# Key scores of two heads: one 128-row product per chunk, or two 64-row products side by side

## What was changed

For chunks 0 to 7 each head gets products of its own: `kpack` and `qpack` are cut to the 64 rows of the head, the product has 56 columns, and head h writes into bank h of `sT_ps`. The products of the two heads alternate and use different rows of the array and different banks. With a mask, one penalty product of 448 columns per bank stands before all sixteen, as there was one per bank before. Chunks 8 to 11 remain 128-row products of 112 columns in the third bank, whose columns are now laid out by head. `pT` is laid out by head too, so both exponentials and the operand of `weigh` change their access patterns, not their sizes.

```diff
-TB = KCH // SB
+HJ = 8
@@
-        pT = sb("pT", [C, 2, KCH * ROWS])
+        pT = sb("pT", [C, 2, 2, KCH * T])
@@
-                for k in banks:
-                    whole = [j for j in range(k * TB, (k + 1) * TB) if keys_of(j) == KC]
-                    for group in ([j for j in range(k * TB, (k + 1) * TB) if keys_of(j) < KC], whole):
-                        if not group:
-                            continue
-                        j0, m, c0 = group[0], keys_of(group[0]), (group[0] - k * TB) * ROWS
+                if banks[0] == 0:
+                    if masked:
+                        for h in range(2):
+                            pe.matmul(sT_ps[:, h, 0:HJ * T].rearrange("x (j q) -> x j q", q=T), res["identb"][:, :], pen[:, s, 0:HJ, :], start=True, stop=False)
+                    for j in range(HJ):
+                        for h in range(2):
+                            r = slice(h * QW, h * QW + QW)
+                            mm = pe.matmul(sT_ps[:, h, j * T:(j + 1) * T], kpack[r, s, t, j * KC:(j + 1) * KC], qpack[r, s, t, h, 0:T],
+                                           start=not masked, stop=(not masked or j == HJ - 1))
+                else:
+                    for group in ([KCH - 1], list(range(HJ, KCH - 1))):
+                        m = keys_of(group[0])
+                        last_bank = sT_ps[0:m, 2, 0:ROWS * (KCH - HJ)].rearrange("x (h j q) -> x j h q", h=2, q=T)
                         if masked:
-                            pe.matmul(sT_ps[0:m, k, c0:c0 + len(group) * ROWS].rearrange("x (j h q) -> x j h q", h=2, q=T), res["identb"][:, 0:m],
-                                      pen[:, s, j0:j0 + len(group), :].unsqueeze(2).to_broadcast([C, len(group), 2, T]), start=True, stop=False)
+                            pe.matmul(last_bank[:, group[0] - HJ:group[-1] + 1 - HJ, :, :], res["identb"][:, 0:m],
+                                      pen[:, s, group[0]:group[-1] + 1, :].unsqueeze(2).to_broadcast([C, len(group), 2, T]), start=True, stop=False)
                         for j in group:
-                            c = (j - k * TB) * ROWS
-                            mm = pe.matmul(sT_ps[0:m, k, c:c + ROWS].rearrange("x (h q) -> x h q", q=T), kpack[:, s, t, j * KC:j * KC + m], qpack[:, s, t, :, 0:T],
+                            mm = pe.matmul(last_bank[:, j - HJ, :, :], kpack[:, s, t, j * KC:j * KC + m], qpack[:, s, t, :, 0:T],
                                            start=not masked, stop=(not masked or j == group[-1]))
@@
-                    mm = pe.matmul(pv_ps[32 * g:32 * g + 32, (t % HALF) * ROWS:(t % HALF + 1) * ROWS], vx[0:m, s, j, t, :], pT[0:m, t % 2, j * ROWS:(j + 1) * ROWS], start=(j < 4), stop=(j >= KCH - 4))
+                    mm = pe.matmul(pv_ps[32 * g:32 * g + 32, (t % HALF) * ROWS:(t % HALF + 1) * ROWS], vx[0:m, s, j, t, :], pT[0:m, t % 2, :, j * T:(j + 1) * T], start=(j < 4), stop=(j >= KCH - 4))
@@
-                act.activation(pT[:, t % 2, 0:2 * TB * ROWS].rearrange("p (k w) -> p k w", k=2), sT_ps[:, 0:2, 0:TB * ROWS], ACT.Exp).then_inc(p_ready, 1)
+                act.activation(pT[:, t % 2, :, 0:HJ * T], sT_ps[:, 0:2, 0:HJ * T], ACT.Exp).then_inc(p_ready, 1)
                 act.wait_ge(t_done, 2 * n + 2)
-                act.activation(pT[:, t % 2, 2 * TB * ROWS:], sT_ps[:, 2, 0:TB * ROWS], ACT.Exp).then_inc(p_ready, 1)
+                act.activation(pT[:, t % 2, :, HJ * T:], sT_ps[:, 2, 0:ROWS * (KCH - HJ)].rearrange("p (h w) -> p h w", h=2), ACT.Exp).then_inc(p_ready, 1)
```

## The computation

```python
q = query @ qw.T + qb
k = key @ kw.T + kb
v = value @ vw.T + vb
qh, kh, vh = (split(q), split(k), split(v))        # 16 heads of 8 channels
scores = jnp.einsum('bhqd,bhkd->bhqk', qh * scale, kh)
scores = jnp.where(mask[:, None] == 0, jnp.float32(-1000000000.0), scores)   # first layer only
probs = jax.nn.softmax(scores, axis=-1)
out = jnp.einsum('bhqk,bhkd->bhqd', probs, vh)
out = out.transpose(0, 2, 1, 3).reshape(out.shape[0], -1, H * DH)
return out @ ow.T + ob
```

## Baseline

| what | value |
|---|---|
| time, median of 3 | 2383.79 us |
| profiled execution: its own time, its span | 2394.35 us, 2392.6 us |
| PE (matmuls) busy | 2226.8 us (93%), 30996 instructions |
| PEld (weight loads) busy | 1563.2 us (65%) |
| DVE busy | 1527.2 us (64%) |
| ACT busy | 1362.7 us (57%) |
| granted TensorE clock, mean | 0.962 |
| L571, products of `key_scores` | 6144, 549.0 us busy, 213 ns mean |
| L567, penalties | 1024, 284.3 us busy, 306 ns mean |
| second cross attention, 1310 to 2130 us: PE busy | 775.47 of 820 us |

### Profiler output for the unedited kernel

The page is one execution under the profiler, slowest core; times in us unless marked ns, Lnnn a source line. Parts: engine busy times, 40 slices in busy tenths (PEclk is TensorE's granted clock), DMA queues, the critical chain, the costliest instruction groups (busy, mean ns, idle before and its releaser), DMA issues. The chain is left out here.

```text
span 2392.6 us, 77346 instructions
## 1 busy us (share of the span) xinstructions
PE 2226.8 (93%) x30996; PEld 1563.2 (65%) x30996; DVE 1527.2 (64%) x4479; ACT 1362.7 (57%) x2346; POOL 820.6 (34%) x686
## 2 busy tenths in 40 slices
PE   4899999999999999899868799999999999997998
PEld 2577777777767777678744476776777777664554
DVE  3677677676767767467634677777777777763222
ACT  2566666666666666512321476777777677763443
POOL 4555555555555555035400422322222223210000
PEclk8999999999999999989968899999999999998999
DMA  5666555555555655100000555465464554521000
GB/s 147 153 147 142 139 139 139 139 139 139 145 139 146 143 149 145 37 1 0 0 17 31 117 139 122 105 142 119 112 145 109 124 138 105 131 66 71 1 0 15
DMA packets 86930, 247.46 MB, mean 103 GB/s; under 512 B 17488, under 2 KB 19344, under 8 KB 86288
## 3 DMA queue, kind: packets, MB, share of 16 engines
q1 hardware_dynamic: 78032, 197.35, 34.4%
q10 hardware_dynamic: 8640, 46.08, 7.0%
HBM read 91.92 MB, written 0.92 MB: 39 GB/s over the span
## 5 line engine op out<-in xcount | busy, mean ns | idle before, releaser
L826 DVE CUSTOM_DVE_ANT_0 p_scratch<-p_row_ps,p_maskb 128x500 f32<-128x500 f32 x768 | 502.9, 673 | 257.1 <-issue 246.0
L828 DVE TENSOR_REDUCE p_mxp<-p_row_ps 128x1 f32<-128x500 f32 x768 | 496.5, 673 | 185.3 <-PE p_row_ps L548 183.7
L548 PE MATMUL p_row_ps<-p_kpack,p_qpack 128*128 128x500 bf16 x1536 | 547.9, 381 | 38.2 <-DVE p_mxp L828 14.0
L571 PEld LDWEIGHTS p_sT_ps<-p_qpack,p_kpack 128*128 128x128 bf16 (+1 forms) x6144 | 441.0, 100 | 217.2 <-issue 57.3
L571 PE MATMUL p_sT_ps<-p_qpack,p_kpack 128*128 128x112 bf16 (+1 forms) x6144 | 549.0, 213 | 7.9 <-issue 2.6
L712 ACT ACTIVATE p_pT<-p_sT_ps 128x896 f32<-128x896 f32 x512 | 469.5, 917 | 63.6 <-PE p_sT_ps L571 56.0
L457 POOL TENSOR_TENSOR p_kpart<-p_krest,p_zero 128x500 bf16<-128x500 f32 x192 | 196.7, 1024 | 640.1 <-DVE p_krest L851 639.8
L587 PE MATMUL p_pv_ps<-p_pT,p_vx 128*32 128x112 f32 (+1 forms) x12288 | 405.9, 263 | 8.5 <-issue 7.5
L587 PEld LDWEIGHTS p_pv_ps<-p_pT,p_vx 128*32 128x32 f32 (+1 forms) x12288 | 285.9, 109 | 52.2 <-issue 9.8
L567 PE MATMUL p_sT_ps<-p_pen,identb 128*128 128x448 bf16 (+2 forms) x1024 | 284.3, 306 | 3.2 <-ACT p_qpack L744 1.9
L714 ACT ACTIVATE p_pT<-p_sT_ps 128x448 f32<-128x448 f32 x512 | 279.2, 545 | 0.9 <-PE p_sT_ps L571 0.9
(11 more groups left out here) (208 smaller groups left out, 2484.1 us busy)
## 6 DMA issues: line engine op xcount, KB each, us to landing
p_kpack<-p_kpart SPq DMA_DIRECT2D x768, 187.5 KB, 6.4
x_ctxT<-in_ctxT ACTq DMA_DIRECT2D x60, 750.0 KB, 7.8
p_maskb<-in_mask SPq DMA_DIRECT2D x64, 328.1 KB
p_maskT<-in_maskT SPq DMA_DIRECT2D x32, 336.0 KB, 7.0
e_w<-in_w SPq DMA_DIRECT2D x2, 2048.0 KB, 10.9
x_ctxT<-in_ctxT SPq DMA_DIRECT2D x2, 1500.0 KB, 6.2
p_kpack<-p_ones SPq DMA_DIRECT2D x8, 375.0 KB, 5.9
p_qsel<-in_qsel SPq DMA_DIRECT2D x1, 1536.0 KB, 6.9
```

Source lines behind the costliest of these rows:

```text
L548: pe.matmul(row_ps[:, (SB * t + k) % 2, 0:SW], qpack[:, s, t, :, :].rearrange("x h q -> x (h q)"), kpack[:, s, t, k * SW:(k + 1) * SW], st ...
L571: mm = pe.matmul(sT_ps[0:m, k, c:c + ROWS].rearrange("x (h q) -> x h q", q=T), kpack[:, s, t, j * KC:j * KC + m], qpack[:, s, t, :, 0:T], ...
L826: dve.tensor_tensor_reduce(scratch[:, turn, :], bank, maskb[:, s, k * SW:(k + 1) * SW].bitcast(F32), 1.0, -3.0e38, ALU.add, ALU.max, mxp[: ...
L828: dve.tensor_reduce(mxp[:, t, k:k + 1], bank, AX.X, ALU.max).then_inc(s_taken, 1)
```

## Expected

TensorE was taken to bound the kernel; per pass 0.22 us new products plus 0.20 us shape changes minus 0.40 us old products, times 512, gave about +15 us: forecast 2400 us, range 2290 to 2450.

## Timing with the edit

New time over old: 1.0166, so slower.

| | before | after |
|---|---|---|
| time, median | 2385.93 us (2382.36 to 2390.08, 4 runs) | 2426.4 us (2420.01 to 2429.53, 4 runs) |
| ratio | | 1.0166, 95% interval 1.0135 to 1.0196 |
| profiled execution: its own time, its span | 2394.35 us, 2392.6 us | 2420.01 us, 2418.2 us |

The kernel became 40 us slower by the medians. The two profiled executions lie 26 us apart, because the one of before took longer than its four timed runs and the one of after is the quickest of its own; what follows splits the 26 us, and the experiments the 40.

What follows compares the result with a forecast made beforehand.

Steps and rivals of the forecast that it cites:

- the direction: Whole kernel: slower, chance 0.50; faster 0.36, within 0.3% 0.14.
- TensorE bounds the cross attentions: First cross attention: TensorE's matmuls are busy 926.43 of 950 us, so TensorE bounds the kernel where the change acts.
- a change of its stream arrives almost whole: All 512 passes: what is added to or taken from TensorE's stream reaches the end almost whole.
- two 56-column products would run side by side in the 28 ns of one: Score products of each pass: sixteen on 64 rows, two at once, take 0.22 us, replacing eight that cost 0.40 us.
- two changes of the array's shape: Each pass, between the 64-row products and the 128-row penalties and row scores: 0.10 us per change, 0.20 us together.
- sum of 20 to 30 ns per pass: Each pass: 0.22 us new products plus 0.20 us shape changes minus 0.40 us old products, +0.02 to +0.03 us.
- the last one, from the pass to the kernel: Whole kernel: the sum per pass times 512 passes gives about +15 us.
- The strongest way to the other side: Each pass: a row-shape change costs nothing, saving 0.18 us, 90 us in all, about 2293 us; faster had chance 0.36.

## Afterwards

### Why the forecast had the direction right and the size too small

The main cause of the measured 40 us: TensorE runs short of instructions. Eight more products and eight more weight loads per pass make its program 8192 instructions longer, 266 packets of 16 KB instead of 234. While the key-packing transfers run, packets start late, and with more instructions per microsecond TensorE more often comes to the end of what it has. In the traces the idle time that ends 1.25 to 1.55 us after such a packet landed grew from 11.2 to 29.3 us. Four runs show that the added instructions under this traffic are the cause:

- Sixteen products on all 128 rows (the added instructions, no shape change, nothing side by side) took 2428.5 us, 1.0137 of the kernel before (1.0102 to 1.0171), with 32.0 us of these stalls; 7.6 us of its loss are its longer stream.
- Eight products of double width on 64 rows each, two at once (both shape changes, no added instructions, half of these scores left out), took 2386.07 us, 0.9968 (0.9953 to 0.9983), with 6.3 us of these stalls.
- With the key-packing transfers cut to 64 of 1500 keys from the third batch on (the other keys left out) the changed kernel took 2377.18 us and the kernel before 2367.97 us: 9 us apart instead of 40, with the packet counts unchanged and stalls of 0.5 us and none.

So about 9 of the 40 us come from the arithmetic of the passes, and about 31 us are there only under this traffic. Of these 31 us, 18 are seen as supply stalls in the two profiled executions, which lie only 26 us apart; that the rest is of the same kind is likely and not shown.

Point by point:

- The forecast said that TensorE bounds the cross attentions and that a change of its stream arrives almost whole. In the first layer it did: 183 ns per batch of eight passes, for 25 ns a pass. In the second layer less than half arrived, 85 ns per batch, since TensorE waits for VectorE in some passes there.
- It said that two 56-column products would run side by side in the 28 ns of one. The trace has 13 ns per product, 26 ns per pair, and 26 ns per product when they take all 128 rows: right, a little better.
- It charged 0.10 us for each of two changes of the array's shape, from the way in and out of a two-column shape in the kernel before. Measured: 0.10 to 0.11 us in, 0.10 us out. This is what eats the gain: 0.18 us of stream saved, 0.20 us lost in changes. The Trainium skill, in "TensorEngine Tiling (Array Packing)", section "Key Properties", says that changing the tiling mode drains the engine; the trace agrees, with these 0.10 us each way.
- Its sum of 20 to 30 ns per pass was right as a sum: 25 to 27 ns, of which 10 ns are a term that it did not have, a slower second row score (211 to 221 ns).
- The step that failed is the last one, from the pass to the kernel: 512 passes times that sum (10 to 15 us, of which it took the upper end), as if nothing but the stream itself could cost time. Of the +15 us some 9 arrived, and what it put at nothing cost about 31 us more. The kernel before already showed waits for "issue" (7.5 us before the value products alone, up to 1.8 us each), in places where neither a semaphore nor another engine held TensorE. A term for twice as many products of half the width was missing: +15 us were forecast, +40 us measured. The direction was forecast for a reason that holds, but for the smaller part of the loss. That 2426.4 us lies inside the range of 2290 to 2450 us is luck in so far as no term of the forecast stands for the larger part.
- The strongest way to the other side, a free change of row shape and 2293 us, did not come: the row change costs as much as the column change.

What stays open: the two profiled executions are only 26 us apart, so of the 40 us between the medians some 14 were not seen in a trace. And the kernel with eight wide products had fewer stalls than the kernel before at the same packet count; whether that hangs on where the packets fall between the transfers was not settled. Both kernels gained at least 15 us more from the cut of the transfers than their supply stalls, and that part is not explained either.

### What to carry to other kernels

Splitting a product in two halves that run side by side saves stream only for as long as the array keeps that shape: here 16 short products per entry saved 0.18 us and the way in and out cost 0.20 us, so such a block would have to be longer, or its neighbours of the same shape, which no run here tried. In an unrolled program count the instructions too: short idle times of TensorE put down to "issue", ending shortly after a packet of the instruction queue, point to a program that arrives too late, and here 4096 added products with their weight loads made that worse (11.2 to 29.3 us). The transfers that ran at the time decided how much it cost (0.5 us with them cut), so look at both queues together.

### What was not expected of the hardware

- After a late instruction packet landed, TensorE went on only 1.27 to 1.65 us later; the longest such stop was 3.4 us.
- The 16 KB packets themselves took about as long whether late or not (1.3 us for those that began over 10 us after the one before, 1.2 us for the others, medians in the changed kernel); what varied was when they began. In the changed kernel the packet of 1489.00 was followed by one at 1501.39, with key-packing and context transfers in between, while the median distance is 7.1 us.
- Weight loads of 64 rows by 128 columns are not slower than those of 128 rows (93 against 96 to 99 ns), and the second product of a pair starts 3 to 4 ns after the first.
